# Second attention of a two-layer network: its queries, weights and key biases rearranged

**Trace summary.** The page is one execution under the profiler, slowest core; times in us unless marked ns, Lnnn a source line. Parts: engine busy times, 40 slices in busy tenths (PEclk is TensorE's granted clock), DMA queues, the critical chain, the costliest instruction groups (busy, mean ns, idle before and its releaser), DMA issues. The chain is left out here.

```text
span 1861.4 us, 35280 instructions
## 1 busy us (share of the span) xinstructions
PE 1608.0 (86%) x12227; PEld 1297.3 (70%) x12227; DVE 1233.7 (66%) x3483; ACT 978.0 (53%) x1722; POOL 890.2 (48%) x787
## 2 busy tenths in 40 slices
PE   6899999999999996978356899999999999866893
PEld 5788888888888885967223566766667666554682
DVE  3288888888888884373612667667767776757644
ACT  3355555555555554141113777777777776633452
POOL 2266445555445610000325676656676765302756
PEclk9999999999999999989656999999999999996897
DMA  4632332322333213400100001000001032026575
GB/s 154 193 81 71 98 89 70 75 67 68 101 88 74 70 20 129 166 1 16 52 17 17 18 18 35 19 18 18 18 18 35 18 125 67 21 68 242 141 144 149
DMA packets 90472, 134.54 MB, mean 72 GB/s; under 512 B 11236, under 2 KB 71556, under 8 KB 89703
## 3 DMA queue, kind: packets, MB, share of 16 engines
q1 hardware_dynamic: 80454, 113.17, 20.5%
q0 software_dynamic: 4368, 11.41, 3.2%
q10 hardware_dynamic: 5520, 8.26, 1.2%
HBM read 107.59 MB, written 32.96 MB: 76 GB/s over the span
## 5 line engine op out<-in xcount | busy, mean ns | idle before, releaser
L533 ACT CAST a_pT_hi<-a_t 125x512 fp32r<-125x512 f32 x336 | 175.3, 595 | 275.6 <-PE a_t L482 275.6
L1591 DVE TENSOR_SCALAR_CACHE_REDUCE a_probs<-a_s 112x500 f32<-112x500 f32 (+1 forms) x384 | 246.1, 664 | 36.4 <-PE a_s L1423 36.1
L1446 PEld LDWEIGHTS a_t<-a_ident,a_probs 112*125 112x125 f32 x1536 | 205.6, 188 | 81.2 <-issue 53.1
L581 DVE CUSTOM_DVE_ANT_0 a_probs<-a_s,cx_mask_add 128x500 f32<-128x500 f32 x336 | 216.6, 674 | 51.0 <-issue 50.9
L1446 PE MATMUL a_t<-a_ident,a_probs 112*125 112x112 f32 x1536 | 241.4, 284 | 8.0 <-ACT a_pT L1523 5.7
L1619 DVE COPY a_pT<-a_t 125x448 f32<-125x448 f32 x192 | 119.6, 623 | 152.1 <-PE a_t L1446 152.0
L594 DVE TENSOR_TENSOR a_pT_lo<-a_t,a_pT_hi 125x512 fp32r<-125x512 f32 x336 | 210.8, 683 | 10.7 <-ACT a_pT_hi L533 10.4
L1531 ACT ACTIVATE a_probs<-a_probs,a_row_min 112x1484 f32<-112x1484 f32 x128 | 197.4, 1542 | 16.7 <-DVE a_row_min L1614 16.7
L555 ACT ACTIVATE a_probs<-a_probs,a_row_min 128x1500 f32<-128x1500 f32 x112 | 175.6, 1568 | 19.9 <-DVE a_row_min L586 19.9
L42 POOL TENSOR_TENSOR cx_cT_hi<-cx_rawT,cx_ones 128x1500 fp32r<-128x1500 f32 x16 | 43.1, 2691 | 278.8 <-DMA cx_raw<-in_ctx 264.9
L1523 ACT COPY a_pT<-a_t 125x448 f32<-125x448 f32 x192 | 102.1, 532 | 135.8 <-PE a_t L1446 135.8
(11 more groups left out here) (390 smaller groups left out, 3777.0 us busy)
## 6 DMA issues: line engine op xcount, KB each, us to landing
ew_routed<-in_expert_w SPq DMA_DIRECT2D x4, 3072.0 KB, 24.6
cx_rawT<-in_ctxT SPq DMA_DIRECT2D x16, 750.0 KB
cx_raw<-in_ctx SPq DMA_DIRECT2D x16, 750.0 KB
a_rawT<-in_ctxT SPq DMA_DIRECT2D x16, 750.0 KB, 4.3
y_d<-in_expert_w SPq DMA_DIRECT2D x1, 7552.0 KB, 27.9
y_d<-mx_y SPq DMA_DIRECT2D x59, 128.0 KB, 3.0
cx_q_raw<-q_d SPq DMA_DIRECT2D x16, 448.0 KB, 14.4
c_raw<-o_d SPq DMA_DIRECT2D x4, 1792.0 KB, 9.0
```

What stands on the lines that cost most here:

```text
L533: act.copy(pT_hi[unit][:, 4 * f:4 * f + 4, r * RT:(r + 1) * RT], t_ps[f][0:KT, :].rearrange("p (k t) -> p k t", t=RT)).then_inc(turn_hi, 1)
L581: ins = dve.tensor_tensor_reduce(probs[s % 2][:, keys], s_ps[c][:, 0:CK], cx.mask_add[p][:, keys], -SCALE, BIG, ALU.add, ALU.min, part_min ...
L1446: mm = pe.transpose(bank[0:KT, r * TT:(r + 1) * TT], probs[u % 2][:, r, TILE[j] * KT:(TILE[j] + 1) * KT], ident[0:TT, 0:TT])
L1591: dve.tensor_scalar(probs[p][:, r, first + lo:first + CK], s_ps[0:TT, r, lo:CK], -SCALE, BIG, ALU.mult, ALU.min, accum_out=part_min[:, p, ...
```

**Old kernel.**

| What | Before |
| --- | --- |
| Median of 3 runs, us | 1861.86 (1859.88 to 1862.26) |
| Profiled execution: time, us | 1863.24 |
| Profiled execution: span, us | 1861.4 |
| Busy over the span: TensorE, VectorE, ScalarE, GpSimd | 86%, 66%, 53%, 48% |
| 885 to 905 us: TensorE busy, granted clock | 12.29 of 20 us, 0.76 |
| 905 to 940 us: TensorE busy, granted clock | 7.16 of 35 us, 0.50 |
| 960 to 1000 us: TensorE busy, granted clock | 15.88 of 40 us, 0.54 |
| 1040 to 1440 us: TensorE busy, granted clock | 381.94 of 400 us, 1.00 |
| 1040 to 1440 us: VectorE, ScalarE, GpSimd busy, us | 280.57, 298.84, 268.94 |

**Reference program.**

```python
y_dca = y[:, -DCA:, :]
y_main = y[:, :-DCA, :]
kv_dca = (y_dca @ Wkv_dca + bkv_dca).reshape(b, DCA, 2, H, HD)
k_dca = _ln(kv_dca[:, :, 0], kn_dca_w, kn_dca_b)
v_dca = kv_dca[:, :, 1]
q = _ln((x @ Wq + bq).reshape(b, s1, H, HD), qn_w, qn_b)
kv = jnp.concatenate([y_main @ Wk + bk, y_main @ Wv + bv], axis=-1)
kv = kv.reshape(b, s2, H, 2 * HD)
k = _ln(kv[..., :HD], kn_w, kn_b)
v = kv[..., HD:]
ctx = _attn(qT, k.transpose(0, 2, 1, 3), v.transpose(0, 2, 1, 3))
ctx_dca = _attn(qT, k_dca.transpose(0, 2, 1, 3), v_dca.transpose(0, 2, 1, 3))
ctx = ctx + DCA_WEIGHT * ctx_dca
return ctx @ Wo + bo
```

**Modification.**

- `project_heads` and the separate preparation of the weights are gone. `attend_heads` begins with layer norm, queries and the keys of batch 0 in one stage; its early arrays lie in the memory of `probs`.
- The weights and biases of the second attention are loaded and centred (each head's mean over its 16 columns subtracted) during the feed-forward. The queries' weights and bias are centred too, so that no mean is taken of the queries.
- The key bias is added by VectorE while it copies the key half from PSUM; ScalarE copies only the value half. The bias matmuls are gone.
- The extra keys and values of all 16 batches come from two matmuls at the start, pass through DRAM (`dkv_d`), and are loaded into the last 16 rows of the last tile. The context is no longer reordered.
- During the start the key tiles go to two PSUM banks by turns.
- The identity is loaded once. The gathers of the experts have 18 buffers in place of 12, and their last sums go in another order. The rows of the residual lie in memory of the first attention's closing weights.

```diff
-def project_heads(nc, wq, bq, affine_in, ident_in, wo, bv, bo, gate, xs, qT, x2_d):
...
@@ feed_forward
             for n in range(2 * NH):
+                if n == 8:
+                    hw.centre_keys(ch)
+                if n == 10:
+                    hw.centre_key_bias(ch)
+                if n == 12:
+                    hw.centre_queries(ch)
...
+                dve.wait_ge(added, t + 1)
+                dve.bn_stats(hw.stats[:, t, :], xs[:, t, :]).then_inc(hw.counted, 1)
...
+    def less_mean(self, ch, x, mean):
+        ch.link(ch.eng.tensor_reduce(mean, x, AX.X, ALU.add))
+        ch.link(ch.eng.tensor_scalar(mean, mean, 1.0 / HD1, None, ALU.mult))
+        return ch.eng.tensor_tensor(x, x, mean.rearrange("p k (h a) -> p k h a", a=1).broadcast_to(x.shape), ALU.subtract)
...
@@ attend_heads, TensorE
-                pe.matmul(out, cT_hi[:, cols], w_hi[:, :], start=True, stop=False)
-                pe.matmul(out[:, HS:2 * HS], one_rows[:, 0:KT], bias_rows[:, 0, :], start=False, stop=False)
-                pe.matmul(out, cT_hi[:, cols], w_lo[:, :], start=False, stop=False)
-                mm = pe.matmul(out, cT_lo[:, cols], w_hi[:, :], start=False, stop=True)
-                if j == 0:
-                    top = kv_ps[0:DCA, :]
-                    pe.matmul(top, dcaT[:, :], w[:, 1, :], start=True, stop=False)
-                    mm = pe.matmul(top[:, HS:2 * HS], one_rows[:, 0:DCA], bias_rows[:, 1, :], start=False, stop=True)
-                mm.then_inc(kv_made, 1)
+                before = n - 1 if n < BEFORE else n
+                wait(pe, k_kept, before)
+                out = kv_bank(b, j)[0:own, :]
+                pe.matmul(out, cT_hi[:, cols], hw.w_hi[:, :], start=True, stop=False)
+                pe.matmul(out, cT_hi[:, cols], hw.w_lo[:, :], start=False, stop=False)
+                pe.matmul(out, cT_lo[:, cols], hw.w_hi[:, :], start=False, stop=True).then_inc(kv_made, 1)
...
+            for pos in range(3):
+                project(0, pos)
+            turn_tokens(pe, None, xn, xnT, [s_ps[:, 0, :], s_ps[:, 1, :]], ident, xn_ready, xn_turned, xn_kept, xn_kept)
+            for t in range(NTILE):
+                make_queries(t)
+                project(0, 3 + t)
+            project(0, NKT - 1)
             for pos in range(AHEAD):
                 project(1, pos)
+            turn_tokens(pe, None, q, qT, [s_ps[:, 0, :], s_ps[:, 1, :]], ident, q_normed, q_turned, q_turn_kept, q_turn_kept)
...
@@ attend_heads, ScalarE
-                act.copy(vk[:, v:k + 1:k - v, TILE[pos], :], kv_ps[0:KT, :].rearrange("p (a n) -> p a n", a=2)
-                         ).then_inc(kv_kept, 1)
+                act.copy(vk[0:own, b % NV, pos, :], kv_bank(b, pos)[0:own, 0:HS]).then_inc(v_kept, 1)
...
@@ attend_heads, VectorE
+            def keep_keys(b, pos):
+                own = own_keys(pos)
+                dve.wait_ge(v_kept, NKT * b + pos + 1)
+                if b >= NK:
+                    dve.wait_ge(k_turned, NCH * (2 * (b - NK) + 1) + pos // 4 + 1)
+                dve.tensor_tensor(vk[0:own, NV + b % NK, pos, :], kv_bank(b, pos)[0:own, HS:2 * HS], hw.bias[0:own, 0, :], ALU.add
+                                  ).then_inc(k_kept, 1)
...
@@ attend_heads, VectorE, at the end of each slot j
+                    projected, pos = projected_in(t, j)
+                    if projected < B:
+                        keep_keys(projected, pos)
...
@@ attend_heads, GpSimd, before the pipeline
             for c in range(NCH):
-                square(0, c)
+                split(0, c)
...
+            square(0, 0)
+            split(1, 0)
+            square(0, 1)
+            split(1, 1)
+            square(0, 2)
             norms(0)
             for c in range(NCH):
                 normalise(0, c)
-            for c in range(NCH):
-                split(pool, 1, c)
+                if c == 0:
+                    queries(0)
+            split(1, 2)
...
@@ mix_experts
-    NX, NS, NY, LAG, AHEAD = 12, 8, 4, 4, 5
+    NX, NS, NY, LAG, AHEAD = 18, 8, 4, 4, 5
```

More of the change, by code:

```diff
@@ L850, in feed_forward, with _ @@
         block = ctx.enter_context(nc.Block())
+        @block.sync
+        def _(sp):
+            hw.load(sp)
         @block.tensor
         def _(pe):
-            pe.wait_ge(fw.id_loaded, 16)
             pe.wait_ge(fw.w2_loaded, 32)
@@ L970, in _ @@
                                          ALU.mult, ALU.add).then_inc(added, 1)
+                dve.wait_ge(added, t + 1)
+                dve.bn_stats(hw.stats[:, t, :], xs[:, t, :]).then_inc(hw.counted, 1)
 GH = H1 // 2
 WG = GH * HD1
-def project_heads(nc, wq, bq, affine_in, ident_in, wo, bv, bo, gate, xs, qT, x2_d):
[L980 to L1076, removed]
-            ch.link(dve.tensor_scalar(mean[:, :], mean[:, :], 1.0 / HD1, None, ALU.mult))
-            ch.link(dve.tensor_tensor(heads(q), heads(q), of_head(mean), ALU.subtract))
-            ch.link(dve.tensor_tensor(heads(sq), heads(q), heads(q), ALU.mult))
-            ch.link(dve.tensor_reduce(var[:, :], heads(sq), AX.X, ALU.add))
-            ch.link(dve.tensor_scalar(var[:, :], var[:, :], RSQRT / HD1, EPS_HEAD * RSQRT,
-                                          ALU.mult, ALU.add))
-            rsqrt(ch, r[:, :], var[:, :], t1[:, :], t2[:, :])
-            for half in range(2):
-                qh = q[:, 4 * half:4 * half + 4, :].rearrange("p n (h e) -> p (n h) e", e=HD1)
-                rh = r[:, half * NG // 2:(half + 1) * NG // 2].rearrange("p (g a) -> p g a", a=1)
-                dve.tensor_tensor(qh, qh, rh.broadcast_to([TT, NG // 2, HD1]), ALU.mult).then_inc(q_ready, 4)
@@ L1090, in attend_heads, with __init__, load, split @@
[L1090 removed]
+class HeadsWeights:
+    COLS = 2 * 2 * WG
+    def __init__(self, sc, a, raw):
+        self.a = a
+        self.w = raw.rearrange("p (k c) -> p k c", k=2)
+        self.wo = raw[:, 0:CH * D].rearrange("p (c d) -> p c d", c=CH)
+        self.w_hi = sc.sb("w_hi", [DC, self.COLS], F32R)
+        self.w_lo = sc.sb("w_lo", [DC, self.COLS], F32R)
+        self.bias = sc.sb("bias", [128, 2, 2 * WG])
+        self.wq = sc.sb("wq", [128, CH, D])
+        self.bq, self.bo = sc.sb("bq", [TT, D]), sc.sb("bo", [TT, D])
+        self.bv = sc.sb("bv", [128, 2, CH])
+        self.q_affine, self.affine = sc.sb("q_affine", [128, 2]), sc.sb("affine", [128, 4])
+        self.pair_mask, self.pair_sel = sc.sb("pair_mask", [128, 2]), sc.sb("pair_sel", [TT, 2 * HD1])
+        self.ones = sc.sb("ones", [128, 1])
+        self.mean = sc.sb("mean", [128, 2, 2 * GH])
+        self.stats = sc.sb("stats", [TT, NTILE, 6])
+        self.loaded, self.ones_set, self.centred = sc.sem("ld"), sc.sem("ones_set"), sc.sem("centred")
+        self.split_steps, self.counted = sc.sem("split_steps"), sc.sem("counted")
+    LOADS = 10
+    def load(self, sp):
+        a = self.a
+        sp.dma_start(self.w[:, :, :], a["wvk"]).then_inc(self.loaded, 16)
+        sp.dma_start(self.bias[:, :, :].rearrange("p k c -> p (k c)"), a["bk"].partition_broadcast(128)).then_inc(self.loaded, 16)
+        sp.dma_start(self.wq[:, :, :], a["wq1"].rearrange("(c p) d -> p c d", p=128)).then_inc(self.loaded, 16)
+        sp.dma_start(self.bq[:, :], a["bq1"].partition_broadcast(TT)).then_inc(self.loaded, 16)
+        sp.dma_start(self.bo[:, :], a["bo"].partition_broadcast(TT)).then_inc(self.loaded, 16)
+        sp.dma_start(self.bv[:, :, :], a["bv"]).then_inc(self.loaded, 16)
+        sp.dma_start(self.q_affine[:, :], a["q_affine"]).then_inc(self.loaded, 16)
+        sp.dma_start(self.affine[:, :], a["affine"]).then_inc(self.loaded, 16)
+        sp.dma_start(self.pair_mask[:, :], a["pair_mask"]).then_inc(self.loaded, 16)
+        sp.dma_start(self.pair_sel[:, :], a["pair_sel"]).then_inc(self.loaded, 16)
+    def split(self, pool):
+        pool.wait_ge(self.ones_set, 1)
+        pool.wait_ge(self.centred, 1)
+        upper_part(pool, self.w_hi[:, :], self.w[:, 0, :], self.ones).then_inc(self.split_steps, 1)
+        pool.wait_ge(self.split_steps, 1)
+        pool.tensor_tensor(self.w_lo[:, :], self.w[:, 0, :], self.w_hi[:, :].bitcast(F32), ALU.subtract
+                           ).then_inc(self.split_steps, 1)
+    def less_mean(self, ch, x, mean):
+        ch.link(ch.eng.tensor_reduce(mean, x, AX.X, ALU.add))
+        ch.link(ch.eng.tensor_scalar(mean, mean, 1.0 / HD1, None, ALU.mult))
+        return ch.eng.tensor_tensor(x, x, mean.rearrange("p k (h a) -> p k h a", a=1).broadcast_to(x.shape), ALU.subtract)
+    def centre_keys(self, ch):
+        ch.eng.wait_ge(self.loaded, 16 * self.LOADS)
+        x = self.w[:, :, 2 * WG:4 * WG].rearrange("p k (h e) -> p k h e", e=HD1)
+        self.less_mean(ch, x, self.mean[:, :, :]).then_inc(self.centred, 1)
+        ch.eng.wait_ge(self.centred, 1)
+    def centre_key_bias(self, ch):
+        x = self.bias[:, :, :].rearrange("p k (h e) -> p k h e", e=HD1)
+        self.less_mean(ch, x, self.mean[:, :, :]).then_inc(self.centred, 1)
+        ch.eng.wait_ge(self.centred, 2)
```

(133 more changed lines are left out.)

360 lines of the change are left out of this document (169 added, 191 removed).

**Predicted.** It took the second attention's head as bound by serial order, with nothing full, and its loop by TensorE, busy 382 of 400 us. 1862 - 60 (head) - 20 (loop) - 4 (identity) + 3 (weights) = 1781 us, between 1750 and 1813.

**Outcome.** Faster: a run takes 3.8% less time than it did.

The kernel took 1790.6 us (median of 4, 1788.4 to 1794.8) against 1861.3 us before (median of 4): a ratio of 0.962, 95% interval 0.960 to 0.964. The profiled execution took 1788.4 us, with a span of 1786.6 us.

A forecast was written before the change was run, and what follows sets the result against it.

The forecast's parts named there:

- The head, predicted 60 us shorter: From the feed-forward's last row to the second attention's first scores read: 129.4 us would become about 70, 60 saved.
- One term: In the head: twelve key tiles of batch 0 with the query tiles between them, about 35 us.
- two: In the head: about 8 us of norm and first load; some 25 us for norms, scaling, turning and first scores.
- The last term: At the head's end: norms, scaling, turning and first scores would take some 25 us.
- The loop, predicted 20 us shorter: Second attention's loop, some 640 us: 20 us credited of the 32 that removed matmuls would free.
- The first size: Loop, TensorE: half the removed matmuls' recorded time comes free, about 20 us per 400, 32 over the loop.
- the second: Loop, VectorE: bias adds of 0.42 us a tile and waits for ScalarE leave only 20 of 32 us credited.
- The rival named in the prediction: Loop: VectorE's wait for ScalarE's value copies delays probability copies 0.4 us a slot, costing 77 us; about 1885 us; slower 0.04.
- The small terms: First attention no longer waits for the identity, 4 us credited; weights' work inside the feed-forward costs perhaps 3 us.

**Why the prediction was right in sum, and which term was mis-sized.**

**The main cause.** The kernel became 70.7 us faster, 1861.3 to 1790.6, because the head of the second attention, from the feed-forward's last row to the first scores read, fell from 129.4 to 62.3 us. With four of its rearrangements undone together (queries ahead of the keys, batch 1's splits behind the norms, one PSUM bank at the start, weights loaded and prepared in the stage) the head took 109.3 us and the kernel 1837.8: 47 of the 67 us are these four, shown by that run. Undone one at a time they lengthened the head by 5.9, 10.7, 11.8 and 7.2 us; the last is from the shortest of four executions, whose median was 14.8 us above the new kernel's. The other 20 us no run put back. The traces place most of them. From the start of the last query tile's bias add to the first turn of the queries it was 14.3 us before and 6.5 with all four undone: the mean of the queries is gone from VectorE (4.9 us, 898.60 to 903.50), and ScalarE squares them. TensorE's 19.2 idle us between the two old stages (916.2 to 935.4) are gone too, though preparation in the stage puts 9 us in front of the first turn (18.0 against 8.9 us from the end of the feed-forward's last row). That is 8 and 10 us, argued from the traces and not tested.

**The head, predicted 60 us shorter: 67.** The reason held in part. Of the causes that it named, queries and keys in one stage gave 5.9 us when undone alone and the earlier weights 7.2; the mean that is gone stands for some 8, as argued above. The second PSUM bank, with 11.8 us the largest of the single ones, it did not name, and the late start of batch 1, with 10.7, only as the end of the old order. Its sizes did not hold. The new head was added up from 8 us of norm and first load, about 35 for the twelve key tiles with the queries between them, and some 25 for norms, scaling, turning and first scores; these stretches took 13.3, 17.5 and 31.4. One term was twice too large and two were 5 to 6 us too small, so that the total came out within 8 us is partly luck.

The key tiles were priced at the pace of before, four in 11.9 us. A little of that was not theirs: the stretch ended with the matmuls of the extra keys (965.10 to 966.84), and the four tiles before took 10.2 us (947.42 to 957.61). For the rest, the pace was not the tile's own price. It was one bank that TensorE and ScalarE used in turns, at half the clock. With all four rearrangements undone a tile took 2.56 us at a granted clock of 0.50, where the new kernel's stretch had 1.00, and with the queries ahead but two banks the twelve took 11.9 us. Tiles of the new kernel with one bank or two, at either clock, give the second bank 0.9 to 1.2 us of the 1.55 us that a tile gained, and the clock the rest. The two levels are 1.2 and 2.4 GHz, and TensorE fell to the lower after standing idle: in the new kernel the tiles' matmuls took 0.40 us up to 908 us, and after 3.7 us of idling they took 0.63, at a granted clock of 0.50 (911.9 to 917.5). The Trainium skill, "TensorE: Matmul & The Clock Gate", Part 1, says that the throttled clock is the default state and that activity releases it; the traces here agree, with 0.50 and 1.00 for the same tiles.

The last term grew by something that the prediction did not see: the first scores were ready at 931.9 us (matmuls of 1.11 us from 930.81) and were read at 938.2, since VectorE, in order, first waited 6.9 us for GpSimd's squares of batch 1. GpSimd in its turn had stood idle for 8.0 us, until 928.4, for the turned queries, which its list puts ahead of those squares. Before the change the scores were read as soon as they were ready. No run took that wait away.

**The loop, predicted 20 us shorter: 6.7.** This is the term that was mis-sized. It had two steps: half of the removed matmuls' recorded time, 32 us, would come free on TensorE, and VectorE's share would eat 12. The first size was off, the second nearly right. With the key bias left out of the loop and ScalarE copying whole tiles, a unit took 18.60 us against 19.24 before the change: 20 us over 32 units are what the removed matmuls are worth, if nothing else that changed in the loop counts. VectorE then took back 13 of them. With only the order of the two halves reversed, so that VectorE no longer waits for ScalarE, the kernel took 1780.4 us in place of 1790.6, and VectorE's wait of 63.2 us in 400 was replaced by one of 30.3 us for TensorE. So the greater part of what was lost is not the 0.42 us add, which the prediction had right to the hundredth, but the wait ahead of it, in the list that also reads the scores. The prediction argued from a VectorE that is busy nearly 90%; its own numbers give 331 of 400 us, 83%, and 81% was measured. The rival named in the prediction, a delay of 0.4 us a slot by this very wait, was the right mechanism at about an eighth of its price: 10 us, not 77. The wait itself was no shorter, 63.2 us over 111 tiles or 0.57 us each, so most of it fell into time that the loop did not need.

That wait can't simply be dropped: the Trainium skill, "PSUM — Partial Sum Buffer", section "PSUM bank collisions raise a hardware error", says that two engines may not access one bank in the same 32 partitions at once, reads included. No run here shows a collision. Reversing the order keeps one engine behind the other, and only chooses which.

**The small terms.** The stage up to the end of the first attention became 3.6 us shorter, and 4 were credited for the identity. But its first score matmul started only 1.7 us earlier (76.39 in place of 78.10 us), since a wait of 5.6 us came in place of that of 7.5; the rest came later in the stage and has no cause shown, so this near hit is luck. The feed-forward lost 1.3 us, 3 were charged. The end of the kernel, where the gathers got more buffers, stayed within 1.4 us.

**The sum.** A gain of 81 us was forecast; the spans show 74.8 and the medians 70.7. In the spans the head gave 7 us more and the loop 13 less than forecast, and the small terms agree within 0.1. That the sum came so close rests in part on errors of opposite sign. The last 4 us are the profiled executions themselves, which lay farther apart than the medians.

**What to carry to other kernels.**

When a serial start is to be estimated, ask of each row what paces it: a tile time measured in a starved stretch holds the round trip of one PSUM bank and the half clock, and here a second bank and a filled stretch took both away. The rearrangements of this start were worth more together than one by one: 47.1 us against 35.6 in the traced heads, 47.2 against 39.8 in the kernel's times. That each fills a gap which the others open is argued from the traces, not tested, and one of the four single times scattered by 12 us.

When an eviction is divided between two engines, one of them waits for the other. Let the engine with less to do wait: here ScalarE was busy 273 us of 400 and VectorE 325, and the same work with ScalarE as the second was worth 10 us.

**What the runs showed that was not expected.**

The twelve key tiles of batch 0 took 31.5 us before the change and 11.9 us with two banks behind the queries: a factor of 2.6 for nearly the same work (the 31.5 hold 1.7 us of the extra keys' matmuls). The bias matmuls, removed in between, were not what slowed them: with one bank and half clock the tile without them came every 2.56 us, with them every 2.53 us.

The matmuls removed from the loop have records of 45.6 us in 400 (32.6 and 10.3, and 2.7 of the extra keys' bias rows). What the loop gained without them, with ScalarE copying whole tiles, is 0.64 of 19.24 us a unit, or 13 us in 400: less than a third of what the records say.
